# First expert block at a fixed place, routed rows made by GpSimd, results handed over by halves

### What is the reference?

```python
def _L0_ffn_ref(x, ln1_w, wq, wk, wv, wo, ln2_w, gate_w, w1, w2, w3):
    ...
    def moe(h, gate_w, w1, w2, w3):
        ...
        probs = jax.nn.softmax(t @ gate_w, axis=-1)
        topw, topi = jax.lax.top_k(probs, TOPK)
        topw = topw / jnp.sum(topw, axis=-1, keepdims=True)
        combine = jnp.zeros((T, E), t.dtype).at[jnp.arange(T)[:, None], topi].add(topw)
        up = jnp.einsum('th,ehf->etf', t, w1)
        gated = jax.nn.relu(up) * jnp.einsum('th,ehf->etf', t, w3)
        down = jnp.einsum('etf,efh->eth', gated, w2)
        out = jnp.einsum('eth,te->th', down, combine)
        ...
    h = x + attention(rmsnorm(x, ln1_w), wq, wk, wv, wo)
    return h + moe(rmsnorm(h, ln2_w), gate_w, w1, w2, w3)
x = L0_attn_X
x = x + _layernorm(_L0_attn_ref(_layernorm(x, axis=-1), ...), axis=-1)
x = x + _layernorm(_L0_ffn_ref(_layernorm(x, axis=-1), ...), axis=-1)
```

### What does the change do?

Expert 0 is given at least one block, so that block 0 is always expert 0 and slot region 0. Its three weight matrices are then loaded at the start of the routing's last part without the computed block owner, ahead of the store of `z`, and its rows without a register. The scaled rows `t_rows` are written by GpSimd (`make_rows`, both copies at once, 128x512) in place of VectorE (one copy) and ScalarE (the other), for all four sequences. The scale is computed ahead of taking the last logits. The causal mask is loaded during the linear layer (its place in memory comes from a single `square` buffer in place of two), and `first_slot` and `block_ids` during the attention. In the linear layer two small steps of the fourth sequence change places with larger ones of the third. The two halves of a block's result are announced one by one to ScalarE and GpSimd, and in the last block half 0 is finished earlier. ScalarE runs one small square root before the last norm's own.

```diff
-        square = sb("square", [P, 2, D])
+        square = sb("square", [P, D])
...
-            sp.wait_ge(first_loaded, 32)
+            sp.dma_start(first["causal"][:], dram["causal"]).then_inc(first_loaded, 16)
+            sp.wait_ge(first_loaded, 48)
 
...
-                if b * TS + t >= 2:
-                    act.wait_ge(ksquares, b * TS + t - 1)
-                act.activation(square[:, t % 2, :], kv[:, b % 2, t, 0:D], ACT.Square, accum_out=ksum[:, b, t:t + 1]).then_inc(ksquares, 1)
+                if b * TS + t:
+                    act.wait_ge(ksquares, b * TS + t)
+                act.activation(square[:], kv[:, b % 2, t, 0:D], ACT.Square, accum_out=ksum[:, b, t:t + 1]).then_inc(ksquares, 1)
...
             make_z(2)
+            deviation("x1", 3)
             high_hT(2)
-            deviation("x1", 3)
             make_zn(3)
...
             measure("x1", 3)
+            scale_x1(3)
             low_hT(2)
-            scale_x1(3)
...
-            sp.dma_start(causal[:], dram["causal"]).then_inc(causal_loaded, 16)
...
-            def copy_rows(b, i):
-
-                act.wait_ge(rows_ready, b)
-                act.copy(t_rows[:, 2 * i:2 * i + 2, 1, 0:D], t_rows[:, 2 * i:2 * i + 2, 0, 0:D]).then_inc(rows_copied, 1)
...
-                        if (o, what, j) == (4, "score", 1):
-                            copy_rows(b, 0)
-                        if (o, what, j) == (4, "mix", 3):
-                            copy_rows(b, 1)
                     if what == "turn" and n % 2:
...
-            copy_rows(B, 0)
-            copy_rows(B, 1)
...
+            def make_rows(b):
+
+                pool.wait_ge(scale_ready, b)
+                for i in range(TS):
+                    row = keep["z"][:, (b - 1) * TS + i, :].unsqueeze(1).to_broadcast([P, TOPK, D])
+                    pool.tensor_scalar(t_rows[:, i, :, 0:D], row, scale_bits[:].bitcast(F32)[:, i:i + 1], None, ALU.mult).then_inc(rows_made, 1)
+                pool.wait_ge(rows_made, b * TS)
 
...
+                    if routes(b) and k == 2:
+                        make_rows(b)
...
+            make_rows(B)
...
-            dve.wait_ge(causal_loaded, 16)
...
+                dve.wait_ge(rows_free, b)
...
-                for _ in range(3):
+                for n in range(3):
                     link(dve.tensor_tensor(newton[:], scale, scale, ALU.mult))
                     yield
                     link(dve.scalar_tensor_tensor(newton[:], newton[:], -0.5, mean_square[:], ALU.mult, ALU.mult))
                     yield
-                    link(dve.scalar_tensor_tensor(scale, newton[:], 1.5, scale, ALU.add, ALU.mult))
-                    yield
+                    last = dve.scalar_tensor_tensor(scale, newton[:], 1.5, scale, ALU.add, ALU.mult)
+                    if n < 2:
+                        link(last)
+                        yield
+                last.then_inc(scale_ready, 1)
+                dve.wait_ge(scale_ready, b)
+                yield
+                if b == B:
+                    dve.wait_ge(logits_in_psum, 2 * (B - 1) + TS)
+                    dve.tensor_copy(logits[:].rearrange("p t e -> p (t e)"), ps[:, PROJ, 0:TS * E]).then_inc(logits_taken, 2)
...
-                dve.wait_ge(rows_free, b)
-                for i in range(TS):
-                    last = dve.tensor_scalar(t_rows[:, i, 0, 0:D], tile_of(b, i), scale[:, i:i + 1], None, ALU.mult)
-                    if i < TS - 1:
-                        yield
-                last.then_inc(rows_ready, 1)
-                yield
-
...
-            dve.wait_ge(logits_in_psum, 2 * (B - 1) + TS)
-            dve.tensor_copy(logits[:].rearrange("p t e -> p (t e)"), ps[:, PROJ, 0:TS * E]).then_inc(logits_taken, 2)
...
-        sp.dma_start(first_slot[:], dram["first_slot"]).then_inc(loaded, 16)
-        sp.dma_start(block_ids[:], dram["block_ids"]).then_inc(loaded, 16)
+        for x in keep["raw"]:
+            weights = dram[x].rearrange("e (c p) n -> e p c n", p=P)
+            sp.dma_start(keep["raw"][x][:], weights[0]).then_inc(keep["raw_loaded"][x], 16)
         sp.dma_start(dram["sum_rows"][(B - 1) * S:T].rearrange("(t p) d -> p t d", p=P), keep["z"][:, (B - 1) * TS:, :])\
           .then_inc(keep["z_stored"], 16)
-        sp.wait_ge(owners_ready, 1)
-        e = sp.value_load(keep["block_expert"][0:1, 0:1], min_val=0, max_val=E - 1)
-        for x in keep["raw"]:
-            weights = dram[x].rearrange("e (c p) n -> e p c n", p=P)
-            sp.dma_start(keep["raw"][x][:], weights[bass.ds(e, 1)].rearrange("o p c n -> (o p) c n")).then_inc(keep["raw_loaded"][x], 16)
...
+        link(dve.tensor_scalar(nblocks[:, 0:1], nblocks[:, 0:1], 1.0, None, ALU.max))
...
-        load_rows(0, 0)
+        sp.dma_start(rows[:, 0], slot_rows[0]).then_inc(rows_loaded[0], 16)
+        sp.wait_ge(keep["owners_ready"], 1)
...
-                pe.wait_ge(result_ready, j)
-            for first, past in ((0, Q - 1), (Q - 1, Q)):
-                for h in range(BH):
-                    for q in range(first, past):
-                        if h == 0:
-                            pe.wait_ge(split["w2"], j * CH + q + 1)
-                            pe.wait_ge(gated_split, j * Q + q + 1)
-                        for m in (2 * q, 2 * q + 1):
-                            for a, b in PASSES:
-                                last = pe.matmul(ps[:, DOWN + h, 0:D], gatedT[a][:, m, h * P:(h + 1) * P],
-                                                 parts["w2"][b][:, par, m, :],
-                                                 start=((m, a, b) == (0, 0, 0)), stop=((m, a, b) == (FC - 1, *PASSES[-1])))
-            last.then_inc(down_in_psum, 1)
+                pe.wait_ge(result_ready, BH * j)
+            order = ((0, 0, Q - 1), (1, 0, Q - 1), (0, Q - 1, Q), (1, Q - 1, Q))
+            if is_last(j):
+                order = ((0, 0, Q - 1), (1, 0, Q - 2), (0, Q - 1, Q), (1, Q - 2, Q))
+            for h, first, past in order:
+                for q in range(first, past):
+                    pe.wait_ge(split["w2"], j * CH + q + 1)
+                    pe.wait_ge(gated_split, j * Q + q + 1)
+                    for m in (2 * q, 2 * q + 1):
+                        for a, b in PASSES:
+                            last = pe.matmul(ps[:, DOWN + h, 0:D], gatedT[a][:, m, h * P:(h + 1) * P],
+                                             parts["w2"][b][:, par, m, :],
+                                             start=((m, a, b) == (0, 0, 0)), stop=((m, a, b) == (FC - 1, *PASSES[-1])))
+                if past == Q:
+                    last.then_inc(down_in_psum, 1)
...
-            act.wait_ge(down_in_psum, j + 1)
             act.wait_ge(token_taken, j + 1)
             act.wait_ge(result_free, j + 1)
             for h in range(BH):
-                last = act.activation(result[:, par, h, :], ps[:, DOWN + h, 0:D], ACT.Copy, scale=share[:, par, h:h + 1])
-            last.then_inc(result_ready, 1)
+                act.wait_ge(down_in_psum, BH * j + h + 1)
+                act.activation(result[:, par, h, :], ps[:, DOWN + h, 0:D], ACT.Copy, scale=share[:, par, h:h + 1]).then_inc(result_ready, 1)
...
-            pool.wait_ge(result_ready, j + 1)
-            pool.sem_inc(pool_passed, 1)
             for h in range(BH):
+                pool.wait_ge(result_ready, BH * j + h + 1)
                 pool.indirect_dma_start(dram["sum_rows"], bass.IndirectOffsetOnAxis(token[:, par, h:h + 1], 0), result[:, par, h, :], None,
                                         compute_op=ALU.add).then_inc(scattered, 16)
...
+        act.activation(warm[:], keep["eps"][:, 0:1], ACT.Sqrt)
```

More of the change, by code:

```diff
@@ L566, in _ @@
             add_q(3)
-            pool.wait_ge(first_loaded, 32)
+            pool.wait_ge(first_loaded, 48)
             for x in ("wkv", "wq0"):
@@ L783, in attention @@
         wo = sb("wo", [P, KT, D])
-        causal = sb("causal", [P, S])
+        causal = first["causal"]
         k_raw = first["k_raw"]
@@ L835, in attention @@
         SCORES, TURN, MIX, PROJ = 0, 4, 6, 7
-        causal_loaded = sem("causal_loaded")
         wo_loaded = sem("wo_loaded")
@@ L870, in attention @@
         odds_ready = sem("odds_ready")
-        rows_ready = sem("rows_ready")
-        rows_copied = sem("rows_copied")
+        scale_ready = sem("scale_ready")
+        rows_made = sem("rows_made")
         tokens_set = sem("tokens_set")
@@ L999, in _ @@
                                  (before[:], dram["before"]), (expert_ids[:], dram["expert_ids"]), (token_ids[:], dram["token_ids"]),
-                                 (count[:, 0, :], dram["first_slot"])):
+                                 (count[:, 0, :], dram["first_slot"]), (keep["first_slot"][:], dram["first_slot"]),
+                                 (keep["block_ids"][:], dram["block_ids"])):
                 sp.dma_start(part, source).then_inc(routing_loaded, 16)
@@ L1014, in _ @@
             over_pairs(sp, pair_of)
-            sp.wait_ge(routing_loaded, 16 * 6)
```

(22 more changed lines are left out.)

### What does the profiler show before the change?

How to read it: one execution, slowest core, us unless ns; L and a number is a source line. 1 busy time by engine, 2 the same in 40 slices (tenths; PEclk the granted TensorE clock), 3 DMA queues, 4 the chain that set the end, 5 groups by cost and what they waited for, 6 DMA issues and landing times. The chain is left out here.

```text
span 1364.2 us, 25709 instructions
## 1 busy us (share of the span) xinstructions
PE 1262.0 (93%) x8604; PEld 1046.9 (77%) x8604; DVE 867.2 (64%) x2355; ACT 842.1 (62%) x2156; POOL 698.6 (51%) x710
## 2 busy tenths in 40 slices
PE   6988999999999999999999999909999999999991
PEld 3665777777777777777777777709999999999991
DVE  4684555555577655487555586548777777777764
ACT  4466766666666566566666666417666666777653
POOL 4566767767676787766778667221222121122220
PEclk9998999999999999999999999959999999999995
DMA  9933111011111202111111210147667766676634
GB/s 287 288 94 103 56 40 48 25 56 32 56 40 42 58 24 67 40 56 40 44 58 34 64 31 21 44 155 240 205 199 215 215 211 198 201 212 197 207 78 131
DMA packets 130834, 150.42 MB, mean 110 GB/s; under 512 B 8224, under 2 KB 117136, under 8 KB 130704
## 3 DMA queue, kind: packets, MB, share of 16 engines
q1 hardware_dynamic: 122544, 138.52, 32.8%
q0 software_dynamic: 8160, 10.26, 4.3%
HBM read 116.62 MB, written 32.14 MB: 109 GB/s over the span
## 5 line engine op out<-in xcount | busy, mean ns | idle before, releaser
L1242 ACT ACTIVATE probs<-ps,shift 128x256 f32<-128x256 f32 (+3 forms) x512 | 267.0, 529 | 158.7 <-DVE shift L1439 153.4
L1439 DVE CUSTOM_DVE_ANT_0 ps<-ps,causal 128x256 f32<-128x256 f32 (+3 forms) x512 | 244.2, 511 | 165.6 <-PE ps L1071 156.3
L1858 PE MATMUL ps<-rowsT_high,w_high 128*128 128x256 f32 x736 | 210.7, 286 | 2.7 <-DVE rowsT_low L1993 1.8
L1966 POOL DMA_INDIRECT sum_rows<-result,token x46 | 71.9, 1564 | 270.9 <-ACT result L1923 263.9
L1858 PE MATMUL ps<-rowsT_high,w_low 128*128 128x256 f32 x736 | 208.2, 283 | 0.0
L1858 PE MATMUL ps<-rowsT_low,w_high 128*128 128x256 f32 x736 | 207.9, 283 | 0.0
L1070 PE MATMUL ps<-k_high,q_parts 128*128 128x256 f32 (+3 forms) x512 | 183.4, 371 | 7.0 <-PEq L44 3.6
L1986 DVE TENSOR_TENSOR w_low<-w_raw,w_high 128x512 fp32r<-128x512 f32 x276 | 180.8, 684 | 12.3 <-ACT w_high L1901 12.3
L1158 PE MATMUL ps<-ident,probs 128*128 128x128 f32 x1280 | 182.9, 276 | 3.6 <-DVE probsT L1594 2.5
L1901 ACT CAST w_high<-w_raw 128x512 fp32r<-128x512 f32 x276 | 160.7, 617 | 24.1 <-DMA w_raw<-in_w 24.1
L1168 PE MATMUL ps<-probsT,v 128*64 128x256 f32 x1280 | 168.0, 390 | 2.8 <-DVE probsT L1594 2.2
(11 more groups left out here) (238 smaller groups left out, 2741.9 us busy)
## 6 DMA issues: line engine op xcount, KB each, us to landing
w_raw<-in_w SPq DMA_DIRECT2D x69, 1024.0 KB, 5.1
slot_rows<-zeros SPq DMA_DIRECT2D x10, 1677.0 KB, 19.3
scales<-row_scales SPq DMA_DIRECT2D x124, 128.0 KB, 3.2
wq_raw<-in_wq SPq DMA_DIRECT2D x31, 256.0 KB, 2.7
rows<-slot_rows SPq DMA_DIRECT2D x23, 258.0 KB, 5.1
wkv_raw<-in_wkv SPq DMA_DIRECT2D x15, 256.0 KB, 2.7
x<-in_x SPq DMA_DIRECT2D x4, 512.0 KB, 6.1
wo<-in_wo SPq DMA_DIRECT2D x1, 2048.0 KB, 12.3
```

The source lines that it names most:

```text
L1242: act.activation(probs[:, u % 2, h, 0:n], ps[:, SCORES + h, 0:n], ACT.Exp, bias=shift[:, u % 2, h:h + 1], scale=-1.0, accum_out=total[:, p ...
L1439: dve.tensor_tensor_reduce(bank, bank, causal[:, S - n:S], -float(HD) ** -0.5, -NEG, ALU.add, ALU.min, shift[:, u % 2, h:h + 1]).then_inc( ...
L1858: last = pe.matmul(ps[:, UP + m % 4, at:at + BLK], parts[x][a][:, par, c, m * P:(m + 1) * P], rowsT[b][:, par, c * BLK:(c + 1) * BLK], sta ...
```

### How long did it take before?

| | before |
|---|---|
| median of 3 runs | 1367.98 us (1367.93 to 1368.62) |
| profiled execution, own time | 1366.05 us |
| its span in the profile | 1364.2 us |
| TensorE busy, whole span | 1262.0 us (93%) |
| VectorE / ScalarE / GpSimd busy | 867.2 / 842.1 / 698.6 us |
| TensorE busy from 70 to 860 us | 765.81 of 790 us |
| TensorE busy from 895 to 940 us | 19.80 of 45 us, granted clock 0.68 |
| TensorE busy from 1328 to 1364 us | 6.66 of 36 us, granted clock 0.62 |
| rate of DMA from 895 to 940 us | 224 GB/s |

### Faster or slower?

Run time went down by 1.0%.

| | before | after |
|---|---|---|
| median | 1368.12 us (4 runs, 1367.93 to 1368.62) | 1354.63 us (4 runs, 1353.79 to 1355.18) |
| ratio, 95% interval | | 0.990 (0.9883 to 0.9917) |
| profiled execution, own time | 1366.05 us | 1354.46 us |
| its span | 1364.2 us | 1352.7 us |
| GpSimd busy | 698.6 us | 722.5 us |

The kernel is 13.5 us faster by the medians and 11.5 us by the two profiled executions. The traces can account for the 11.5. Times of the kernel before spread: two later sets had medians of 1366.93 us (17 runs) and 1367.63 us (9 runs), from 1364.57 to 1369.86. The changed kernel has no later set, so an experiment is also read by its distance from the kernel before of its own set.

What follows compares the result with a forecast made beforehand. TensorE limits inside attention and experts; the change acts on the edges, bound by a chain of small steps, transfers and issues. 1.7 + 1.0 + 3.7 + 0.5 + 0.3 + 1.9 = 9.1 us off 1367.98; predicted 1359.0, range 1355.5 to 1363.5.

Steps and rivals of the forecast that it cites:

- the rows taken off VectorE: In the attention, GpSimd's idle 6 us per sequence take the four row steps; claimed gain: nothing.
- the early mask: At the attention's start, the scores are there about 1.8 us before the mask's first use; loading it early gives about 1.7 us.
- the early weights: At the routing's end, weights issued about 9 us earlier cut the last scatter's transfer from 7.16 to about 3.5: 3.7 us.
- The exchanged steps: In the linear layer, the fourth sequence's zn waited 1.52 us for its scale; exchanging steps gives back about 1.0 us.
- the rows' address: At the load of block 0's rows, doing without a register saves about 0.5 us.
- The routing: Before the last scatter, rows leave VectorE and the scale precedes the logits: about 1.9 us, less 1.6 taken back, 0.3 left.
- the feared stretching: In the routing, GpSimd running beside VectorE's small steps lengthens them; 1.6 us of the 1.9 us gain was taken back.
- The halves: At the experts' end, half 0 is ready 1.4 us before the last product, so the first scatter starts sooner: 1.9 us.
- The table of the square root: At the end, before the last norm, the table is off the chain; no separate gain was given.
- The way to end slower: GpSimd's column scaling takes some 5 us a step, holding the last scatter back about 11 us: about 1372 us; slower 0.05.

### Why was the prediction wrong?

The forecast was 1359.0 us, 9.1 us faster, within 1355.5 to 1363.5. Measured were 1354.63 us, 13.5 us faster. The main cause of the larger gain was forecast as zero: taking the routed rows off VectorE won 3.4 us inside the attention, and alone it made the kernel before 6.1 us faster. The first pair, with the early mask, won as much in the trace, 3.4 us, and was forecast at 1.7. A step failed the other way: the early weights, forecast as the largest term at 3.7 us, gave 1.35 in the trace.

**Main cause: the rows taken off VectorE, forecast at nothing in the attention.** The step was that GpSimd's 6 us of idle time in each routed sequence hold the four row steps, so that nothing changes. They do hold them (four steps of 1.56 us, 6.2 in all). But the step looked only at the engine that got the work. On VectorE the rows stood ahead of a reciprocal (`inverse`) that TensorE, the limit in this stage, was waiting for: 3 waits of 1.1 us, which the list of TensorE's waits showed before the change. From the sixth to the last pair of the attention the change won 3.4 us. With the rows put back on VectorE and the rest of the change kept, this stretch took 2.8 us more and the three waits were back; the kernel took 1357.5 us, 2.9 more than the changed one. GpSimd's rows alone, added to the kernel before, made it 6.1 us faster (1361.53 beside 1367.63 us), 4.7 of them in this stretch of its trace. The waits themselves are about 1.1 of the 1.3 to 1.6 us won across each routed pair. ScalarE lost its copies of the rows in the same edit, and no run separates the two, so the other 0.2 to 0.5 us are open. Much of each wait goes with the two engines running side by side: in each routed pair one VectorE row step took 1.36 us, beside a GpSimd step of 1.36 us, where with GpSimd idle four of them took 1.13 together. Why the rows are worth 6.1 us alone and 2.9 to 4.1 within the change is not shown.

**The early mask, forecast at 1.7 us.** By the traces the wait that it removes was about right in size, and what comes with it was left out. From the first score product to GpSimd's first scaling step, the two traces without the early mask took 46.66 and 46.40 us. With it and the granted clock at 0.50 until 119 us (the trace with the rows put back on VectorE) this was 44.85 us, so 1.6 to 1.8 us went with the wait. In the four other traces with it the clock was back at 1.00 from 115 us on and stayed there, and the stretch took 43.30 to 44.06 us, another 0.8 to 1.6. Before the change the clock had come back too, and then fell a second time, to 0.53 and 0.62 from 118 to 122 us. What decides which of the two happens is open, as the early mask was in all five. The mask alone made the kernel 2.0 us faster (1364.96 beside 1366.93 us) and took 2.6 us from this stretch; in the whole change it won 3.4 us.

**The exchanged steps, forecast at 1.0 us.** The attention began 0.77 us earlier. No run took them out alone: with them it began at 109.72 to 110.82 us in four traces, without them at 110.78 to 111.04 in three, so the size is uncertain by some half a us.

**The early weights, forecast at 3.7 us, and 0.5 for the rows' address.** Between the slots and the rows' load the change won only 1.36 us. With the weights loaded late again and all else kept, the kernel took 1354.88 us, 0.3 more, and its trace lost 1.35 us; in that trace the slots and the rows' load were 18.21 us apart, with 18.57 before the change, so the rows' address gave about 0.4. The step that failed is that the weights would be out of the way when the last scatter runs. They were issued as GpSimd began its eight scatters, so weights, z and scatters, about 4.5 MB, now ran at once. The last scatter was issued at 898.14 us, and of the three matrices, issued at 888.1 to 889.0, the slowest took 13.0 us to land. The store of z, put behind the weights, landed after 14.55 us and became the last wait, 0.2 us behind the scatters. Moving it ahead of the weights cured that wait but won only 0.4 us, as the last scatter then still took 5.96 us, with 7.16 before the change and 3.5 forecast. The Trainium skill says in DMA: Bandwidth & Descriptors, section Queues, rings and completion order, that a transfer engine takes turns between the queues that have work; the traces agree as far as a scatter in one queue was slow, 5.96 to 7.33 us, while weights moved in another, and do not show the turns themselves.

**The routing, forecast at 0.3 us.** It won 0.77 us. The scale was ready before the logits were taken, and the feared stretching cost less than the 1.6 us taken back: with GpSimd's rows the last stretch from attention to slots took 23.23 us, with the rows back on VectorE 23.09.

**The halves, forecast at 1.9 us.** From the first `relu` to the last scatter the change won 1.7 us. The other three traces with the halves won 1.8, 1.9 and, with the weights late, 2.5; the two without them won 0.0 and 0.2. No run took the halves out alone. The read of the sums behind it gave 0.3 back. The table of the square root, off the chain by the forecast, moved little at the end: the span from the first read of the sums on is 22.5 us before and 22.3 after.

**The way to end slower.** GpSimd's scaling by a column was feared at 5 us a step, a figure that no run shows; it took 1.56.

The terms found in the traces give 11.5 us. The other 2.0 us between the medians are the kernel before: its profiled execution was 2.1 us under its median of then. Where its slower executions lose their time is open.

### What carries over to other kernels?

When work moves from one engine to another, read two lists: the idle time of the engine that receives it, and what waited behind it on the engine that loses it. A wait of the limiting engine that ends on the old engine right after this work is the gain, though the old engine is idle a third of the time. And loading earlier helps little if much is already being transferred then: count the bytes that now run together. Keep what the next step waits for ahead of the large loads in the same queue; here that was worth 0.4 us.

### What was not expected of the hardware?

- A VectorE step of 128x4 elements with two operands in SBUF (scalar_tensor_tensor) took 2.22 us beside a GpSimd step of 2.36, and 0.16 with nothing beside it, before and after the change. The Trainium skill, SBUF — State Buffer, section Who interferes with whom, states that a VectorE instruction with two SBUF inputs contends with a GpSimd instruction that reads SBUF, and calls the contention an exclusive lock; the trace agrees, as the step ended with GpSimd's. GpSimd's row steps at the routing's end, four of 1.56 us beside VectorE's chain, did less: they stretched four of its steps, 0.60 in place of 0.19 us, 0.38 in place of 0.19, 0.40 in place of 0.17 and 0.67 in place of 0.17, and none was held for the whole of a GpSimd step.
- GpSimd's multiplication of 128x512 elements by a column took 1.56 us, where its cast of the same shape took 0.61 and its subtraction of two tiles 1.29.
- The times of the versions with the rows on VectorE spread by 5.3 us (before), 4.9 (mask alone) and 2.9 (rows put back); of those with GpSimd's rows by 1.4, 0.8, 0.3 and 1.7 (rows alone). The numbers of runs differ (4 to 26), and the cause is open.
- The store of 0.5 MB took 14.55 us to land behind 3 MB in one queue, and 3.4 us ahead of them.
